# Causal masks moved between three engines in a two-pass attention kernel

### Which function is being tuned?

```python
sx = jnp.einsum('bsh,ndh->bnsd', x, hl_w) + hl_b[None, :, None, :]
q = jnp.einsum('bnsd,neod->bneso', sx, wq)
k = jnp.einsum('bnsd,nod->bnso', sx, wk)
v = jnp.einsum('bnsd,nod->bnso', sx, wv)
causal = jnp.where(jnp.tril(jnp.ones((s, s), bool)), 0.0, -jnp.inf).astype(x.dtype)
scores = jnp.einsum('bnesd,bntd->bnest', q, k) * d ** 0.5 + causal
att = jax.nn.softmax(scores, axis=-1)
qkv = jnp.einsum('bnest,bntd->bnesd', att, v)
...
# here: b = 16, nh = 4, ne = 4, s = 512, d = 32
```

### Which lines change?

In the first pass TensorE now adds the triangular mask to the last 128 columns of the wide units too (steps 0 to 7, one more matmul each), as it did for the narrow ones, and VectorE takes a plain maximum in all 11 steps. In the second pass the mask matmul of the diagonal units is dropped; instead ScalarE, right after the exponential that empties a bank, copies the mask into that bank if the unit two further on is a diagonal one, and TensorE's scores are accumulated on top. Only the very first unit keeps the matmul.

```diff
             def reduce(h, u):
...
-                if len(es) == 1:
-
-                    nc.vector.tensor_tensor_reduce(out=src, in0=src, in1=k["causal"][:, N - width:N], scale=1.0,
-                                                   scalar=-3e38, op0=ALU.add, op1=ALU.max,
-                                                   accum_out=row_max[:, h.n % 2, es[0], tile:tile + 1]).then_inc(S["p1_reduced"], 1)
-                    return
...
+            def seed(h, v):
+
+                following = h.g * UNITS2 + v + 2
+                g, w = following // UNITS2, following % UNITS2
+                j, i = unit_pass2(w)
+                if i == j and g < B * NH:
+                    act.wait_ge(S["p2_exp"], following - 1)
+                    nc.scalar.activation(b_p2[:, w % 2].rearrange("p (e q) -> p e q", e=NE), bcast(k["causalT"][:], 1, NE),
+                                         ACT.Copy).then_inc(S["seeded"], 1)
...
                             nc.scalar.activation(prob(h, v).rearrange("p e q -> p (e q)"), b_p2[:, v % 2], ACT.Exp,
                                                  scale=SCALE).then_inc(S["p2_exp"], 1)
+                            seed(h, v)
                         between(bt, n, u)
...
-                                           KS[0:KROWS, h.bt.par, h.n, 0:width], start=(i == 0), stop=(len(es) == 1),
+                                           KS[0:KROWS, h.bt.par, h.n, 0:width], start=(i == 0), stop=False,
                                            skip_group_check=True)
-                if len(es) > 1:
-
-                    ins = nc.tensor.matmul(bank[:, :, P * tile:width], k["ident_bf"][:],
-                                           bcast(k["causal"][:, N - P:N], 1, len(es)), start=False, stop=True,
-                                           skip_group_check=True)
+                ins = nc.tensor.matmul(bank[:, :, P * tile:width], k["ident_bf"][:],
+                                       bcast(k["causal"][:, N - P:N], 1, len(es)), start=False, stop=True,
+                                       skip_group_check=True)
...
-                wait(pe, S["p2_exp"], h.g * UNITS2 + v - 1)
+                seeded = i == j and h.g * UNITS2 + v > 0
+                if seeded:
+                    pe.wait_ge(S["seeded"], h.g * T + j)
+                else:
+                    wait(pe, S["p2_exp"], h.g * UNITS2 + v - 1)
...
-                                       start=True, stop=(i > j), skip_group_check=True)
-                if i == j:
+                                       start=not seeded, stop=(seeded or i > j), skip_group_check=True)
+                if i == j and not seeded:
```

More of the change, by code:

```diff
@@ L786, in phase_ffn @@
     S = {n: sem("f_" + n) for n in (
-        "p1", "p1_reduced", "p2", "p2_exp", "values", "added", "sums", "OT", "mT", "mrow", "minus_max",
+        "p1", "p1_reduced", "p2", "p2_exp", "seeded", "values", "added", "sums", "OT", "mT", "mrow", "minus_max",
         "live01",
```

### Where does the old version spend its time?

The page is one execution under the profiler, slowest core; times in us unless marked ns, Lnnn a source line. Parts: engine busy times, 40 slices in busy tenths (PEclk is TensorE's granted clock), DMA queues, the critical chain, the costliest instruction groups (busy, mean ns, idle before and its releaser), DMA issues.

```text
span 1257.4 us, 22193 instructions
## 1 busy us (share of the span) xinstructions
PE 1107.9 (88%) x7590; PEld 607.5 (48%) x7590; DVE 974.0 (77%) x2573; ACT 643.3 (51%) x1249; POOL 691.9 (55%) x615
## 2 busy tenths in 40 slices
PE   5787886789999999999999999999999999999842
PEld 3554554344555545454555454545455545555421
DVE  5997995556878787878787878888888878787542
ACT  4777885245455554545544545454545454545410
POOL 4676775023555565656555564656565655555653
PEclk8998998689999999999999999999999999999965
DMA  6323341657373746364646565655546374643000
GB/s 192 126 85 116 95 109 21 97 78 103 55 105 61 97 61 94 61 94 60 95 72 89 75 91 76 94 73 82 84 72 94 61 108 62 95 65 48 11 9 8
DMA packets 74528, 99.74 MB, mean 79 GB/s; under 512 B 8240, under 2 KB 35280, under 8 KB 74416
## 3 DMA queue, kind: packets, MB, share of 16 engines
q1 hardware_dynamic: 74416, 98.32, 47.8%
HBM read 21.36 MB, written 4.19 MB: 20 GB/s over the span
## 4 chain that ended last, share of the span: by engine, by line
PE 53%; DVE 23%; DMA 10%; POOL 5%; issue 5%; ACT 2%; SPq 1%; POOLq 0%; DVEq 0%; ACTq 0%
PE b_p L1226 10%; PE b_out L1263 9%; PE b_p L1243 7%; PE b_sum L1276 6%; DVE b_p L945 6%; DMA QS_low<-mrow 5%; DMA QS_high<-q 4%; PE b_tail L1364 3%; PE b_p L1246 3%; PE b_hp L613 2%; PE b_tail L1214 2%; PE b_p L1231 2%; DVE e L368 2%; DVE fx L1027 2%; DVE s_row_max L950 2%
## 5 line engine op out<-in xcount | busy, mean ns | idle before, releaser
L945 DVE CUSTOM_DVE_ANT_0 b_p<-b_p,causal 128x512 f32<-128x512 f32 (+1 forms) x512 | 316.7, 634 | 122.1 <-PE b_p L1226 121.9
L899 POOL TENSOR_TENSOR s_prob<-s_prob,s_prob_j 128x512 f32<-128x512 f32 x192 | 254.5, 1348 | 211.1 <-PE b_out L1263 205.9
L1204 ACT ACTIVATE s_prob_j<-b_p 128x512 f32<-128x512 f32 x384 | 219.8, 595 | 164.7 <-PE b_p L1243 110.5
L1204 ACT ACTIVATE s_prob<-b_p 128x512 f32<-128x512 f32 x256 | 152.5, 597 | 242.7 <-PE b_p L1243 144.2
L1226 PE MATMUL b_p<-KS,QS_low 96*128 96x256 f32 (+3 forms) x512 | 175.7, 401 | 21.8 <-DVE s_row_max L945 17.6
L1226 PE MATMUL b_p<-KS,QS_high 96*128 96x256 f32 (+3 forms) x512 | 157.4, 364 | 0.8
L950 DVE TENSOR_REDUCE s_row_max<-b_p 128x2 f32<-128x512 f32 (+1 forms) x192 | 132.0, 687 | 33.6 <-PE b_p L1231 32.7
L1226 PEld LDWEIGHTS b_p<-KS,QS_low 96*128 96x128 f32 x512 | 89.9, 196 | 134.3 <-DVE s_row_max L945 52.2
L1243 PE MATMUL b_p<-QS_low,KS 98*128 98x512 f32 x320 | 141.0, 441 | 10.5 <-DMA QS_low<-mrow 10.5
L1243 PE MATMUL b_p<-QS_high,KS 98*128 98x512 f32 x320 | 142.2, 446 | 1.9 <-ACT s_prob_j L1204 1.4
L1226 PEld LDWEIGHTS b_p<-KS,QS_high 96*128 96x128 f32 x512 | 88.3, 190 | 81.1 <-DVE s_row_max L950 26.8
(11 more groups left out here) (170 smaller groups left out, 2082.9 us busy)
## 6 DMA issues: line engine op xcount, KB each, us to landing
QS_low<-q SPq DMA_DIRECT2D x96, 256.0 KB, 5.6
QS_high<-q SPq DMA_DIRECT2D x96, 256.0 KB, 6.7
adj<-in_adj SPq DMA_DIRECT2D x16, 1024.0 KB, 5.4
KS<-s SPq DMA_DIRECT2D x48, 256.0 KB, 5.6
live<-live SPq DMA_DIRECT2D x64, 128.0 KB, 8.6
x_all<-in_x SPq DMA_DIRECT2D x16, 256.0 KB, 5.7
out<-fo SPq DMA_DIRECT2D x16, 256.0 KB, 5.2
QS_low<-mrow SPq DMA_DIRECT2D x32, 16.0 KB
```

What stands on the lines that cost most here:

```text
L899: nc.gpsimd.tensor_tensor(to, to, prob_j[:, v - T], ALU.add).then_inc(S["added"], 1)
L945: nc.vector.tensor_tensor_reduce(out=src, in0=src, in1=k["causal"][:, N - width:N], scale=1.0, scalar=-3e38, op0=ALU.add, op1=ALU.max, acc ...
L1204: nc.scalar.activation(prob(h, v).rearrange("p e q -> p (e q)"), b_p2[:, v % 2], ACT.Exp, scale=SCALE).then_inc(S["p2_exp"], 1)
```

### How fast was the old version?

| what | value |
|---|---|
| time, median of 3 runs | 1259.56 us (1258.79 to 1263.16) |
| the profiled execution | 1259.14 us, span 1257.4 us |
| granted TensorE clock, mean | 0.954 |
| busy share of the span: TensorE, VectorE, ScalarE, GpSimd | 88%, 77%, 51%, 55% |
| from 300 to 1200 us: TensorE, VectorE, ScalarE, GpSimd busy | 851.86, 729.14, 451.01, 511.66 us of 900 |
| granted clock from 300 to 1200 us | 1.00 |

### Did it help?

The kernel now needs 4.0% more time.

The changed kernel takes 1309.38 us (median of 4 runs, 1303.69 to 1317.56) against 1259.17 us before: 1.0402 times as long, 95% interval 1.0336 to 1.0467. It is slower by 4%, where 0.9% faster was forecast.

What follows compares the result with a forecast made beforehand. The second stage was taken to set the time, TensorE (53% of the chain) and VectorE (23%) pacing each other; 38 + 15 - 33 - 9 = 11 us saved from 1257.4, so 1248 us, range 1218 to 1280.

Steps and rivals of the forecast that it cites:

- the 38 us that it took for the dropped masks: Second pass, TensorE: removing 255 of 256 wide masks, 0.23 us each, 3% of the chain of waits, saves 38 us.
- the copies, charged at 9 us: Second pass, ScalarE: 255 mask copies of 0.6 us, 150 us of work, delay matmuls and the query copy, costing 9 us.
- VectorE's saving of 0.15 us a wide unit, 15 us on the path: First pass: plain maximum 688 ns against 700 + 140 ns; of 77 us less work, 15 us saved on the path.
- The short masks at 0.10 us each, 33 us on the path: First pass, TensorE: 512 added 128-column masks, 51 us of work, roughly two thirds on the path, cost 33 us.
- The way to slower that the forecast named: Short masks cost 0.19 us, every fourth copy delays TensorE 0.4 us: 65 + 25 against 53, about 1297 us; slower 0.28.

### Why was the forecast wrong?

**What the runs add up to.** The main cause of the 50 us is the copies that ScalarE writes ahead of the diagonal units: without them the kernel took 1284.34 us, with them 1309.38 us. The second is the short masks that TensorE got in the first pass, about 18 us; neither the dropped masks nor the plain maxima paid for them. The largest error of the forecast is the 38 us that it took for the dropped masks: the runs show none of it. It is 38 of the 61 us between the forecast (11 us saved) and the outcome (50 us lost); the copies, charged at 9 us, are another 16 to 20. Every ratio is to the kernel before, at about 1260 us; the third column is the granted clock of the profiled execution, and the last its span x clock, a rough estimate of the span if the clock had never fallen and TensorE had set the pace throughout.

| kernel | time, ratio | clock | batch at the full clock, us | span corrected, us |
|---|---|---|---|---|
| before | 1259 to 1264, 1 | 0.954 | 59.8 to 60.5 | 1200 |
| masks of the first pass alone | 1279.65, 1.0144 | 0.952 | 61.3 to 61.8 | 1219 |
| the same, no mask in the second pass | 1284.34, 1.0171 | 0.944 | 60.6 to 61.2 | 1204 |
| the same, copies on ScalarE into a tile that nobody reads | 1293.46, 1.0244 | 0.945 | 62.0 to 62.2 | 1223 |
| the whole change, TensorE waits for the copies | 1309.38, 1.0402 | 0.93 | 62.5 to 62.6 | 1224 |
| copies alone, first pass as before | 1328.17, 1.0522 | 0.906 | none | 1196 |

Down the table: the short masks cost 1.4%; dropping the long ones returned nothing; the copies cost 0.7% by their place in ScalarE's queue and 1.6% more when TensorE waits for them. These steps hold in this order only: with the copies in place, adding the short masks and plain maxima made the kernel faster, from 1328.17 to 1309.38 us.

The clock has a share in it: in the four runs of the changed kernel it was 0.93, 0.938, 0.94 and 0.941, the corrected spans lie within 5 us of each other (1224 to 1229), and the times within 14 us. By the last column it would be 19 to 34 us of the loss, but that column takes off too much: a batch of 64.87 us at 0.95 would come to 61.6 us, and the batches at the full clock take 62.5. By those batches, 2.0 to 2.4 us longer than before, 16 batches account for 32 to 38 us of the 50 at the full clock, which leaves 12 to 18 us for the clock and the rest (an estimate). By mean batches at the full clock the steps are 60.2 us before, 61.5 with the short masks, 60.9 without the long ones, 62.1 with the copies in the queue and 62.5 with TensorE waiting for them.

**VectorE's saving of 0.15 us a wide unit, 15 us on the path: hardly existed.** The forecast added the row of the fused operation (700 ns) and the row of the accumulator read behind it (140 ns) and set the sum against 688 ns for a plain maximum. The rows overlap. VectorE's rows in the kernel before (start, us):

```profile
714.08 0.69 DVE L945 CUSTOM_DVE_ANT_0 b_p<-b_p,causal 128x512 f32<-128x512 f32 x1
714.69 0.14 DVE L945 DVE_READ_ACCUMULATOR2_ANT s_row_max<- 128x1 f32 x1
714.69 0.73 DVE L945 CUSTOM_DVE_ANT_0 b_p<-b_p,causal 128x512 f32<-128x512 f32 x1
...
706.54 0.56 DVE L945 CUSTOM_DVE_ANT_0 b_p<-b_p,causal 128x384 f32<-128x384 f32 x1
707.01 0.14 DVE L945 DVE_READ_ACCUMULATOR2_ANT s_row_max<- 128x1 f32 x1
707.01 0.68 DVE L1070 TENSOR_TENSOR OT<-b_out,live 128x512 f32<-128x512 f32 x1
```

and in the kernel after:

```profile
712.66 0.68 DVE L944 TENSOR_REDUCE s_row_max<-b_p 128x1 f32<-128x512 f32 x1
713.27 0.68 DVE L1008 TENSOR_TENSOR wo<-b_tail,weight 128x512 f32<-128x512 f32 x1
...
719.18 0.55 DVE L944 TENSOR_REDUCE s_row_max<-b_p 128x1 f32<-128x384 f32 x1
719.65 0.98 DVE L1118 TENSOR_TENSOR fo<-fo,x_all 128x512 f32<-128x512 f32 x1
```

The operation behind starts 0.61 us after a 512-column unit and 0.47 us after a 384-column one, fused or plain; the accumulator read starts together with the next operation and takes next to nothing (a fused unit that starts beside one is 0.73 us long instead of 0.69). With the short masks and plain maxima alone VectorE was busy 49.25 us a batch instead of 50.05, 0.025 us a unit, a sixth of the forecast.

**The short masks at 0.10 us each, 33 us on the path: right for the price, somewhat high for the path.** With them alone TensorE is busy 2.5 us more in a batch, 0.08 us a mask, and the kernel takes 1.4% longer, about 18 us. The forecast of 33 us set against 15 from VectorE is this same 18; the agreement is chance: with VectorE's saving nearly absent, the 18 us are nearly all the masks', and 33 was too high.

**The dropped long masks, 38 us: the step that failed by most.** The forecast took the masks' 3% of the chain of waits as time that would go with them. With the short masks in place and no mask of any sort in the second pass the time was no shorter (1284.34 against 1279.65 us). Even at the full clock a batch got only 0.6 us shorter for 3.0 us less work on TensorE, about 10 us in 16 batches. One wait that grew is shown: TensorE's weight loads wait 24.0 us in 900 us for the negated row maxima instead of 6.3, 1.3 us a batch more.

The clock took back the 10 us: TensorE had less to do and idled more, and the granted clock of the runs went from between 0.952 and 0.956 to between 0.935 and 0.944. The forecast's clock was that of the kernel before, 1.00 from 300 to 1200 us, taken as given.

**The copies, 9 us: far too low.** Their length was right (602 ns against 0.6 us). They cost 2.3%, 25 to 29 us: without them the kernel is at 1284.34 us and 1.0171, the whole change at 1309.38 us and 1.0402. Both ways the forecast named are in the trace: TensorE's weight loads wait 28.5 us for the copies in 900 us, and VectorE's wait for the query copy rises from 8.5 to 48.1 us. With the copy of step 3 put behind the query copy that wait fell to 19.1 us and the time only to 1305.24 us. The forecast's 9 us has no working behind it that could be checked; what it left out is how the stalls of three engines hang together, and the clock. The timeline of the kernel after shows both in the first head of a batch (start, us, engine; in brackets the idle time before and its releaser; L1208 is the exponential, L1191 the copy of the mask, L1234 the mask of the first pass, L1250 the scores of the second, L1270 the products with V):

```profile
726.79 1.57 DVE L1021 SCALAR_TENSOR_TENSOR fx<-sum_a,mixed 128x512 f32<-128x512 f32 x1
...
728.39 0.63 ACT L1164 ACTIVATE mixed<-fx 128x512 f32<-128x512 f32 x1 [0.63 <-DVE fx L1021]
728.93 0.58 ACT L1208 ACTIVATE s_prob_j<-b_p 128x512 f32<-128x512 f32 x1
...
729.30 0.23 PE L1234 MATMUL b_p<-causal,ident_bf 128*128 128x128 bf16 x1
729.54 0.60 ACT L1191 ACTIVATE b_p<-causalT 128x512 f32<-128x512 bf16 x1
...
730.20 0.51 PE L1250 MATMUL b_p<-QS_high,KS 98*128 98x512 f32 x1 [0.66 <-ACT b_p L1191]
...
730.63 1.91 PE L1270 MATMUL b_out<-s_prob_j,V 128*32 128x384 f32 x16
```

ScalarE waits for a long step of VectorE (L1021), so the exponential at 728.93 us is late too; its copy runs until 730.14 us, and TensorE, in order, waits 0.66 us with all that stands behind it. Then the clock falls: the 16 matmuls of L1270 take 1.91 us, and the stretches of 4 us show the granted clock at 1.00, 0.89 and 0.50 (us, busy us and count of TensorE, its weight loads, VectorE, ScalarE, GpSimd; clock; DMA share; GB/s):

```profile
724.00:728.00 4.00, 3.75 (x22) 1.74 (x22) 3.66 (x7) 2.46 (x5) 2.74 (x3) 1.00 0.39 69
728.00:732.00 4.00, 2.79 (x21) 1.04 (x20) 2.88 (x6) 3.54 (x7) 3.46 (x2) 0.89 0.01 4
732.00:736.00 4.00, 4.00 (x37) 2.00 (x29) 2.91 (x5) 1.41 (x3) 0.94 (x1) 0.50 0.49 91
```

But the stall alone does not decide it. Four batches earlier the same kernel has the same wait at the same place, and the clock holds:

```profile
477.07 0.49 PE L1250 MATMUL b_p<-QS_high,KS 98*128 98x512 f32 x1 [0.67 <-ACT b_p L1191]
...
477.50 1.28 PE L1270 MATMUL b_out<-s_prob_j,V 128*32 128x384 f32 x16
```

When TensorE repeated six score matmuls in this stretch of each batch, work that does nothing, the kernel took 1302.24 us instead of 1309.38, by ratios barely clear of the noise (1.0293 against 1.0402), with 0.945 to 0.948 of the clock; most of its batches took 62.1 to 62.8 us. That idle time of TensorE lowers the clock fits both this and the dropped masks, but it is argued and not shown.

**The way to slower that the forecast named** was a short mask of 0.19 us and a stall of 0.4 us at every fourth copy, 1297 us at worst. The masks cost less than half of that. The stall is right in size and in number (28.5 us in 58 waits, 0.5 us each, for about one copy in four). But that worst case still took 53 us off for the dropped masks and VectorE, of which next to nothing came; without this the two costs as measured, 18 us for the masks and 25 to 29 us for the copies, make the loss.

**One more cost, from alignment.** The two small operations that negate the row maxima take 0.17 us each, and about 1.2 us when GpSimd adds at the same time. In the kernel before and with the short masks and plain maxima alone one of the two is hit once a batch; once the long masks are dropped both are, with or without the copies, and TensorE's weight loads wait 23.9 us in 900 us for them in the whole change instead of 11.0. With the copies alone, where both are hit about twice a batch, it is 55.8 us. The Trainium skill, page "SBUF — State Buffer", section "SBUF: two separate sides", says that GpSimd and a VectorE operation with two inputs in SBUF or in a two-port mode take turns at one pair of ports, by an exclusive lock held for a whole instruction. The second of the two operations, with its two inputs in SBUF, agrees with it at 1.19 us beside GpSimd's adds of about 1.25 us; whether the first, with one input and 1.27 us, runs in such a mode no run here shows. Nor did any run take this collision away by itself.

What stays open: why the clock falls in one batch and holds in another at the same place in the code, where the rest of the dropped masks' 38 us went at the full clock (no run dropped them with the first pass as before and no copies in their place), and how the 5.2% of the copies alone divide between the clock and the collisions.

### What carries over to other kernels?

Price an operation from one start to the next start behind it, not by adding the rows of its parts: an accumulator read can lie wholly in the shadow of its neighbour. An engine's share of the chain of waits is not what you get back when you take the work away: here 3.0 us less work in a batch shortened it by 0.6 us, and the clock took that too. So ask which wait comes next, and what the clock does when the freed time becomes idle time. A write by another engine that must land between "the bank is empty" and "fill the bank again" is a wait on the path even where that engine is half idle. And test the halves of a two-part change alone: here each was slower by itself, and the two together less slow than the second alone, so that their costs do not add.

### What did the runs show of the hardware?

TensorE was given less to do and the kernel got no faster: without 256 matmuls of 0.23 us the time was 1284.34 against 1279.65 us, with batches of 61.13 us at the full clock and 64.26 us at 0.95. The reverse is likely too: with six useless matmuls a batch in a stall the kernel took 1302.24 instead of 1309.38 us, barely clear of the noise, at a granted clock of 0.945 to 0.948 instead of 0.93 to 0.941. The same stall of 0.66 us was followed by a fall of the clock in one batch and not in another. And an operation of 16 columns on VectorE that takes 0.17 us at the median took 1.27 us beside GpSimd's add; what TensorE's weight loads waited for it ranged from 6.3 to 55.8 us in 900 us from one variant to the next.
